# Two graph-attention layers: GpSimd gathers each group of 512 edges once, VectorE looks up its ring slot per unit

### Which function is being tuned?

```python
# layer 0: graph attention, 8 heads of 16 channels
emb = (x @ W).reshape(N, 8, 16)
s = leaky_relu(emb_src_score[src] + emb_tgt_score[dst], 0.2); e = exp(s)
out0 = segment_sum(emb[src] * (e / (segment_sum(e, dst)[dst] + 1e-16))[:, :, None], dst)
x = layernorm(x + out0 + bias)
# layer 1: attention with edge features
e = edge_attr @ We
k_j, v_j = k[src] + e, v[src] + e
logits = sum(q[dst] * k_j, -1) / 4
alpha = segment_softmax(logits, dst)
conv = segment_sum(alpha[..., None] * v_j, dst) + x @ Wskip + bskip
h = ln(conv + x) * g1 + b1
x = layernorm(x + ln(ffn(h) + h) * g2 + b2)
```

### Which lines change?

GpSimd no longer follows the units. It gathers each group once, 784 with two of padding (`GPAD`), into the slot `group % 8`, waits for the previous group's four transfers to land, and counts that in the semaphore `landed`. Tables made once (`dreg`, `free_at`) hold for each unit the slot and the number of groups that must have landed, and for each group the number of units that must be done before its slot is free. VectorE loads the first table into registers once in 8 units, waits for `landed` against a register, and reads the rows at an address from a register. GpSimd loads an entry of the second for each group, after issuing the first gather of a group. All source indices are loaded at the start of a layer and copied in pieces of 32 columns by GpSimd. In the second layer k + e goes to `ke` (2 buffers) and v + e to `ve` (4 buffers, with the column of ones set once), where both were written in place before, and a slot is free when v + e is made. The table of keys and values becomes 256 wide instead of 264.

```diff
@@ -25,7 +25,8 @@
 ROW0 = H * HC + H
 AGG = H * HC
 NODE1 = 2 * D
-KV = D + H * HC
+PACK = 16
+GPAD = -(-GROUPS // PACK) * PACK
 CODES = 7
 EDGE_ROWS = 5
 NOT_LAST = 2.0 ** 15
...
@@ -207,11 +215,30 @@
             nc.vector.tensor_scalar(k.ucol[:, :, 2], k.ucol[:, :, 1], -1.0, 2.0 * FAR, ALU.add, ALU.mult).then_inc(step, 1)
             nc.vector.tensor_copy(k.ureg[:, :, 0], grp[:, :]).then_inc(step, 1)
 
+
+
+            nc.vector.tensor_copy(grp_i[:, :], grp[:, :]).then_inc(ready, 1)
+            dve.wait_ge(ready, 1)
+            nc.vector.tensor_scalar(k.dreg[:, 0:UNITS, 0], grp_i[:, :], RING - 1, None, ALU.bitwise_and).then_inc(ready, 1)
+            nc.vector.tensor_scalar(k.dreg[:, 0:UNITS, 1], grp[:, :], 1.0, None, ALU.add).then_inc(ready, 1)
+            dve.wait_ge(counted, 4)
+            for i in range(2):
+                at = slice(i * (GPAD // 2), (i + 1) * (GPAD // 2))
+                nc.vector.tensor_tensor(free_f[:, at], k.unit_row[0:1, at], pm[i][0:1, :], ALU.add).then_inc(ready, 1)
+            nc.vector.memset(k.free_at[:, :], 1).then_inc(ready, 1)
+            nc.vector.memset(k.dreg[:, UNITS:, :], 0).then_inc(ready, 1)
+            dve.wait_ge(ready, 7)
+            nc.vector.tensor_copy(k.free_at[:, RING:GPAD], free_f[:, 0:GPAD - RING]).then_inc(ready, 1)
+
         @block.tensor
         def _(pe):
             pe.wait_ge(begun_s, 1)
             for i in range(2):
                 nc.tensor.matmul(pb[i][:, :], k.ones[0:BLOCKS, :], begun[:, i * half:(i + 1) * half],
+                                 start=True, stop=True).then_inc(counted, 1)
+            pe.wait_ge(met_s, 1)
+            for i in range(2):
+                nc.tensor.matmul(pm[i][:, :], k.ones[0:BLOCKS, :], met[:, i * (GPAD // 2):(i + 1) * (GPAD // 2)],
                                  start=True, stop=True).then_inc(counted, 1)
 
 
...
@@ -482,12 +509,11 @@
     u.p_hot = st.ps(name + "_p_hot", [P, TILES, P], BF16)
     u.p_sum = [st.ps(f"{name}_p_sum{i}", [P, H, HC]) for i in range(sum_banks)]
     u.cols_in = st.ring_sems(name + "_cols_in", RING)
-    u.gathered = st.ring_sems(name + "_gathered", RING)
     u.stored = st.ring_sems(name + "_stored", RING)
     u.ucol_in, u.rel_done, u.hot_done = st.sem(name + "_ucol_in"), st.sem(name + "_rel_done"), st.sem(name + "_hot_done")
     u.hot_mm, u.hot_t_done, u.hot_f_done = st.sem(name + "_hot_mm"), st.sem(name + "_hot_t_done"), st.sem(name + "_hot_f_done")
     u.exp_done, u.wgt_done, u.sum_mm = st.sem(name + "_exp_done"), st.sem(name + "_wgt_done"), st.sem(name + "_sum_mm")
-    u.acc_done, u.pool_passed, u.sp_passed = st.sem(name + "_acc_done"), st.sem(name + "_pool_passed"), st.sem(name + "_sp_passed")
+    u.acc_done, u.sp_passed = st.sem(name + "_acc_done"), st.sem(name + "_sp_passed")
 
 
 def unit_registers(nc, sp, k, regs, j):
...
@@ -518,25 +544,76 @@
         sp.wait_ge(u.stored[p], laps(UNITS - RING + p, p, RING, 16))
 
 
-def load_indices(nc, sp, a, u, j, p, grp, cols_read):
+def load_targets(nc, sp, a, u, j, p, grp):
     if has(j, -RING, UNITS):
-        sp.wait_ge(u.gathered[p], laps(j - RING, p, RING, 16 * TILES))
+        sp.wait_ge(u.rel_done, j - RING + 1)
         gate(sp, u.sp_passed)
-        sp.wait_ge(cols_read, j - RING + 1)
-        gate(sp, u.sp_passed)
-    sp.dma_start(u.cols[:, p, :], a["edge_cols"][bass.ds(grp, 1), :, :].rearrange("o p c -> (o p) c")).then_inc(u.cols_in[p], 16)
-
-
-def gather_rows(nc, pool, u, j, p, table, dest):
-
-
-    pool.wait_ge(u.cols_in[p], laps(j, p, RING, 16))
-    gate(pool, u.pool_passed)
-    add = {} if dest.add is None else {"compute_op": dest.add}
-    for t in range(TILES):
-        nc.gpsimd.indirect_dma_start(
-            out=dest.at(p, t), out_offset=None, in_=table,
-            in_offset=bass.IndirectOffsetOnAxis(ap=u.cols[:, p, t:t + 1], axis=0), **add).then_inc(u.gathered[p], 16)
+    sp.dma_start(u.cols[:, p, :], a["dst_cols"][bass.ds(grp, 1), :, :].rearrange("o p c -> (o p) c")).then_inc(u.cols_in[p], 16)
+
+
+class Gather:
+
+
+
+    def __init__(self, nc, st, k, a, name, table, width):
+        self.nc, self.k, self.a, self.table = nc, k, a, table
+        self.rows = st.sb(name + "_rows", [P, RING, TILES, width])
+        self.src = st.sb(name + "_src", [P, GPAD * TILES], I32)
+        self.index = st.sb(name + "_index", [P, 2, RING * TILES], I32)
+        self.src_in = st.dma_sem(name + "_src_in")
+        self.gathered = st.ring_sems(name + "_gathered", RING)
+        self.indexed, self.landed, self.passed = (st.sem(name + n) for n in ("_indexed", "_landed", "_pool_passed"))
+        self.loaded, self.free = (nc.gpsimd.alloc_register(name + n) for n in ("_loaded", "_free"))
+        self.need = [nc.vector.alloc_register(f"{name}_need{i}") for i in range(RING)]
+        self.unit = [nc.vector.alloc_register(f"{name}_unit{i}") for i in range(2 * RING)]
+
+    def load(self, eng):
+        eng.dma_start(self.src[:, :], self.a["src_cols"]).then_inc(self.src_in, 16)
+
+    def copy_index(self, first, half):
+        self.nc.gpsimd.tensor_copy(self.index[:, half, :], self.src[:, bass.ds(first * TILES, RING * TILES)]).then_inc(self.indexed, 1)
+
+    def on_pool(self, pool, units_read):
+        nc = self.nc
+        pool.wait_ge(self.src_in, 16)
+        self.copy_index(0, 0)
+
+        def step(g, p):
+            slot, half, before = p % RING, p // RING, (p - 1) % RING
+            if slot == 0:
+                pool.wait_ge(self.indexed, laps(g, 0, RING, RING) // RING if isinstance(g, int) else g // RING + 1)
+                gate(pool, self.passed)
+            if has(g, -RING, GPAD):
+                pool.wait_ge(units_read, pool.snap(self.free, min_val=1, max_val=UNITS))
+                gate(pool, self.passed)
+            for t in range(TILES):
+                nc.gpsimd.indirect_dma_start(
+                    out=self.rows[:, slot, t, :], out_offset=None, in_=self.table,
+                    in_offset=bass.IndirectOffsetOnAxis(ap=self.index[:, half, slot * TILES + t:slot * TILES + t + 1], axis=0)
+                ).then_inc(self.gathered[slot], 16)
+                if t == 0 and has(g, 1 - RING, GPAD):
+                    pool.load(self.loaded, self.k.free_at[0:1, bass.ds(g + 1, 1)])
+                    pool.reg_alu(self.free, self.loaded, 1, ALU.max)
+            if has(g, -1, GPAD):
+                pool.wait_ge(self.gathered[before], laps(g - 1, before, RING, 16 * TILES))
+                gate(pool, self.landed)
+            if slot == 0 and has(g, RING, GPAD):
+                self.copy_index(g + RING, 1 - half)
+
+        over_ring(pool, GPAD, PACK, step)
+        pool.wait_ge(self.gathered[RING - 1], GPAD // RING * 16 * TILES)
+
+    def load_units(self, dve, first):
+        dve.load(self.unit, self.k.dreg[0:1, bass.ds(first, RING), :].rearrange("a o c -> a (o c)"))
+        for i in range(RING):
+            dve.reg_alu(self.need[i], self.unit[2 * i + 1], 1, ALU.max)
+
+    def slot(self, dve, i):
+        return dve.snap(self.unit[2 * i], min_val=0, max_val=RING - 1)
+
+    def wait_landed(self, dve, i):
+        dve.wait_ge(self.landed, dve.snap(self.need[i], min_val=1, max_val=GROUPS))
+        gate(dve, self.passed)
 
 
 def unit_scalars(nc, act, k, u, j, p, last_use):
...
@@ -629,7 +700,7 @@
         def _(sp):
             def step(j, p):
                 grp, blk, old = unit_registers(nc, sp, k, regs, j)
-                load_indices(nc, sp, a, u, j, p, grp, u.rel_done)
+                load_targets(nc, sp, a, u, j, p, grp)
                 if has(j, -RING, UNITS):
                     sp.wait_ge(tgt_mm, j - RING + 1)
                     gate(sp, u.sp_passed)
...
@@ -637,18 +708,13 @@
                 if has(j, -RING, UNITS):
                     store_sums(nc, sp, u, j - RING, p, old, agg0)
 
+            gather.load(sp)
             over_ring(sp, UNITS, RING, step)
             store_last_sums(nc, sp, k, u, agg0)
 
         @block.gpsimd
         def _(pool):
-            def step(j, p):
-                if has(j, -RING, UNITS):
-                    pool.wait_ge(u.wgt_done, j - RING + 1)
-                    gate(pool, u.pool_passed)
-                gather_rows(nc, pool, u, j, p, table0, dest)
-
-            over_ring(pool, UNITS, RING, step)
+            gather.on_pool(pool, u.wgt_done)
 
         @block.vector
         def _(dve):
...
@@ -661,9 +727,12 @@
                     place_edges(nc, dve, u, s + 3, (p + 3) % RING)
                 if has(s, 1, UNITS):
                     j, q = s + 1, (p + 1) % RING
-                    dve.wait_ge(u.gathered[q], laps(j, q, RING, 16 * TILES))
+                    if q == 0:
+                        gather.load_units(dve, j)
+                    gather.wait_landed(dve, q)
                     dve.wait_ge(tgt_mm, j + 1)
-                    nc.vector.tensor_tensor(score[:, q, :].rearrange("p (t h) -> p t h", h=H), rows[:, q, :, AGG:], p_tgt[q % 2][:, :, :], ALU.add).then_inc(score_done, 1)
```

(100 more changed lines are left out.)

5 lines of the change are left out of this document (removed).

### What did one profiled run look like?

How to read it: one execution, slowest core, us unless ns; L and a number is a source line. 1 busy time by engine, 2 the same in 40 slices (tenths; PEclk the granted TensorE clock), 3 DMA queues, 4 the chain that set the end, 5 groups by cost and what they waited for, 6 DMA issues and landing times. The chain is left out here.

```text
span 10164.2 us, 287860 instructions
## 1 busy us (share of the span) xinstructions
PE 7263.9 (71%) x72056; PEld 6043.0 (59%) x72056; DVE 6631.8 (65%) x23076; ACT 3801.8 (37%) x10976; POOL 6794.6 (67%) x7189
## 2 busy tenths in 40 slices
PE   3666666666666666665688888888888888888755
PEld 2555555555555555552377777777777777777633
DVE  4444444444444444448888888888888888888776
ACT  0322222222222222220255454454445445444433
POOL 2777777777777777772477777777777777777500
PEclk6555555555555555556799999999999999999877
DMA  6333333333333333334466666666666666666511
GB/s 174 77 75 75 75 75 75 75 75 75 75 75 75 75 75 75 75 75 129 140 169 166 166 166 166 165 166 165 166 165 166 166 165 166 166 165 166 145 50 46
DMA packets 1364250, 1216.74 MB, mean 120 GB/s; under 512 B 626630, under 2 KB 1180246, under 8 KB 1363148
## 3 DMA queue, kind: packets, MB, share of 16 engines
q0 software_dynamic: 297360, 794.74, 29.5%
q1 hardware_dynamic: 1023422, 401.36, 15.3%
q10 hardware_dynamic: 42878, 15.64, 0.6%
HBM read 1020.17 MB, written 190.60 MB: 119 GB/s over the span
## 5 line engine op out<-in xcount | busy, mean ns | idle before, releaser
L537 POOL DMA_INDIRECT e_kv<-kv_table,e_cols x3520 | 3341.7, 949 | 1298.1 <-issue 1004.0
L537 POOL DMA_INDIRECT g_rows<-table,g_cols x3520 | 3339.0, 949 | 1170.4 <-issue 1071.0
L598 PE MATMUL g_p_sum<-g_wgt,g_hot_f 128*128 128x136 f32 x7040 | 1918.6, 454 | 126.7 <-DVE g_wgt L690 34.2
L598 PEld LDWEIGHTS g_p_sum<-g_wgt,g_hot_f 128*128 128x128 f32 x7040 | 1637.2, 330 | 360.4 <-DVE g_wgt L690 309.0
L666 DVE TENSOR_TENSOR g_score<-g_rows,g_p_tgt 128x32 f32<-128x32 f32 x880 | 165.4, 188 | 2471.8 <-DMA g_rows<-table,g_cols 2471.4
L571 ACT CAST g_hot_f<-g_hot 128x512 f32<-128x512 bf16 x880 | 543.7, 618 | 3088.2 <-DVE g_hot L562 3088.2
L579 PE MATMUL g_p_hot<-k_ident_b,g_hot 128*128 128x128 bf16 x3520 | 534.3, 307 | 1606.9 <-DVE g_hot L562 1606.9
L579 PEld LDWEIGHTS g_p_hot<-k_ident_b,g_hot 128*128 128x128 bf16 x3520 | 302.2, 130 | 1681.2 <-DVE g_hot L562 1681.2
L1259 PE MATMUL e_p_e<-k_we,e_attr 128*128 128x256 f32 x3520 | 1056.7, 426 | 4.5 <-DVE e_kv L1104 4.1
L1211 PE MATMUL e_p_sum<-e_wgt,e_hot_f 128*128 128x136 f32 x7040 | 999.8, 286 | 3.0 <-DVE e_wgt L1139 3.0
L1211 PEld LDWEIGHTS e_p_sum<-e_wgt,e_hot_f 128*128 128x128 f32 x7040 | 898.4, 194 | 23.2 <-DVE e_wgt L1139 3.8
(11 more groups left out here) (189 smaller groups left out, 14825.9 us busy)
## 6 DMA issues: line engine op xcount, KB each, us to landing
e_attr<-in_attr_t SPq DMA_DIRECT2D x880, 128.0 KB
e_qblk<-q_table SPq DMA_DIRECT2D x880, 96.0 KB
agg<-g_acc SPq DMA_DIRECT2D x880, 68.0 KB
agg<-e_acc SPq DMA_DIRECT2D x880, 68.0 KB
g_rows<-table,g_cols POOLq DMA_INDIRECT x3520
e_kv<-kv_table,e_cols POOLq DMA_INDIRECT x3520
g_cols<-in_edge_cols SPq DMA_DIRECT2D x880, 6.0 KB, 1.6
g_tblk<-tgt SPq DMA_DIRECT2D x880, 6.0 KB, 1.6
```

Source lines behind the costliest of these rows:

```text
L537: nc.gpsimd.indirect_dma_start(out=dest.at(p, t), out_offset=None, in_=table, in_offset=bass.IndirectOffsetOnAxis(ap=u.cols[:, p, t:t + 1] ...
L598: last = nc.tensor.matmul(u.p_sum[p % banks][:, :, :].rearrange("p h c -> p (h c)"), u.hot_f[:, p, t, :], u.wgt[:, p, t, :, :].rearrange(" ...
```

### What were the times without the change?

| what | value |
|---|---|
| time, median of 3 | 10168.53 us (10158.54 to 10177.92) |
| the profiled execution, its own time | 10165.9 us |
| its span | 10164.2 us |
| PE (TensorE) busy | 7263.9 us, 71% |
| DVE (VectorE) busy | 6631.8 us, 65% |
| ACT (ScalarE) busy | 3801.8 us, 37% |
| POOL (GpSimd) busy | 6794.6 us, 67% |
| POOL instructions | 7189 |

### What did the forecast say?

The prediction took GpSimd's gathers to bound the first layer and, early on, the second, with a unit's ring binding late in the first; 10168 - 270 (first layer) - 310 (second) + 20 (index loading) gave about 9600 us, range 9400 to 9850.

### Faster or slower?

The kernel now needs 1.6% more time.

The changed kernel takes 10333.36 us (median of 4) against 10164.46 us (median of 4): 1.0162 of the time before, 95% interval 1.0145 to 1.018. The forecast was 9600 us, in a range of 9400 to 9850.

What follows compares the result with a forecast made beforehand.

Steps and rivals of the forecast that it cites:

- the prediction's sum, 10168 - 270 - 310 + 20 us: Whole kernel: time before, less first-layer and second-layer savings, plus some 20 us for loading all source indices; about 9600 us.
- 270 us saved in the first layer: First layer: saving from gathering 784 groups instead of 880 units, after about 0.1 ms lost near the end.
- 310 us in the second: Second layer: saving from removing VectorE's row wait, with GpSimd still binding early and VectorE's new register work counted.
- 784 groups of 5.15 us: First layer: GpSimd's gathers, including 0.1 to 0.3 us per group estimated exposed for added work; 4.04 ms.
- a unit's own ring of 4.4 us: First layer, late units: sum matmuls, then VectorE's accumulate, one-hots, weights and small work; binds near the end, adding about 0.1 ms.
- the 0.48 us per unit: Second layer: VectorE's loss to late rows, 275.5 us of 3000; without it a unit takes 4.78 us, 4.2 ms in all.
- about 4.33 ms: Second layer's forecast length: 4.2 ms without row waits, plus GpSimd's 5.15 us binding early and VectorE's register work.
- VectorE's register work: Second layer: new register work on VectorE, claimed to cost 0.05 to 0.1 us per unit.
- the strongest way to slower: Both layers: register load stalls GpSimd 1.0 us per group, 4.70 ms each, kernel about 10,550 us; slower given 0.05.

Runs made afterwards that it cites:

- `e1_hint`: The changed kernel with a branch prefetch hint added at the top of VectorE's second-layer loop; 9583.76 us, 0.9391 of the kernel before.

### Why was the prediction wrong?

**The main cause.** The change put VectorE's second-layer loop at a place in the program where each jump back to its top stalls: 108 waits of 5.7 us on average, 614.2 us in all, where there were 19.3 us before. Nothing else turned the gain into a loss: with a branch prefetch hint on that one loop (an instruction at its top that names the jump back at its end) the changed kernel took 9583.76 us instead of 10333.36 us, and with the loop merely placed so that it starts at slot 0 or at slot 128, without a hint, 9582.71 and 9584.55 us. With the hint the second layer took 4496.2 us instead of 5248.6 us. The packets of the DMA queue that the page calls "instruction" come and go with these gaps: 576 of them, and 41 with the hint or at slot 0; the 535 in between are 5 of 8 KB for each of the 107 jumps back between 108 passes, and in each of ten gaps from 7071 us on two of the five start. That the engine waits there for its code is my inference from this; no view names what it waits for. The failed step is that the prediction's sum, 10168 - 270 - 310 + 20 us, put the jump back of a loop at nothing, wherever the change would move it, and its rivals had no such term either. Without the stall its 9600 us would have been only 16 us off, but by luck: it forecast 270 us saved in the first layer and 310 us in the second, and without the stall they saved 480 and 119 us. Size alone isn't enough: the kernel before, padded to about 268 instructions in that loop, took 1.0001 of its time, and its waits at the top of a pass came to 29.4 us. Why the place that the change gave it is bad wasn't found, nor whether a shorter loop would stall there too.

**That a gather per group would save GpSimd's time: right, and undersized.** The forecast for the first layer was 784 groups of 5.15 us, and 0.1 ms lost again because late units, up to 5 on 4 groups, would be held by a unit's own ring of 4.4 us: 270 us saved. Measured: 480 us. The added register load, register operation and landing wait cost GpSimd next to nothing: a gather with its idle time stayed at 1.25 us. The 4.4 us ring was an overestimate: between 3600 and 4100 us the changed kernel weighted 123 units, 4.07 us each, with GpSimd still issuing a gather every 500/411 = 1.22 us, so it was still GpSimd that set the pace. With the first layer changed alone the kernel took 9496.11 us, the fastest of all runs; 211 us of that gain came from the unchanged second layer, as the next point tells.

**That VectorE's waits for rows in the second layer came from GpSimd's pace: partly wrong.** The prediction took the 0.48 us per unit as the gather's lateness and let the change remove it. But 211 of the layer's 4615 us came from SyncE, which loads the indices: once a pass it issued nothing for 5.9 us around its own jump back, the indices were late, GpSimd waited 276.7 us for them and VectorE 442.6 us for the rows. The kernel before with a hint on SyncE's loop alone took 9961.66 us, the gap 2.5 us, the instruction packets 35 instead of 570, GpSimd's wait for indices 95.7 us and VectorE's for rows 311.6 us; the second layer took 4404.7 us, 5.005 us per unit, which is GpSimd's pace. The clue was in the trace before: GpSimd waiting for index loads while it was thought to be the limit, and 570 instruction packets.

**That the second layer would then take about 4.33 ms: wrong by 170 us, a term of the sum that was mis-sized.** Freed of the stall it took 4496.2 us, 5.11 us per unit, and VectorE set the pace, not GpSimd, which waited 536.6 us for VectorE to free slots. The mis-sized term is VectorE's register work, which the sum had at 0.05 to 0.1 us per unit. In that run VectorE stood idle for 326 us by "issue" (nothing that it waits for shows in the profile) just before the operation that takes the gathered rows, behind the new register wait and register address: 0.27 us in most units, and up to 1.7 us once a pass, at the unit where 16 registers are loaded. That is 0.37 us per unit; before the change the same operation lost 0.8 us by "issue" in the whole run. No run took the lookups out alone, so the share of each of them is not shown. So the second layer's part of the change loses even without the stalls: 4496 us against 4404 us for the old one, once neither stalls at a jump back.

**That the strongest way to slower was GpSimd stalled by its register load: it didn't happen.** The 1.0 us per group of this rival was an assumption that no row priced, and no view shows the making of descriptors by itself, so what could hide a register load wasn't shown either. GpSimd's idle time by issue in the first layer went from 1071 to 877 us for 3520 and 3136 gathers, 0.30 and 0.28 us each.

### What carries over to other kernels?

Where an engine idles for microseconds by "issue" exactly once a pass of a loop, before the body's first instruction, look at the jump before the data, and at the packets of the DMA queue that the page calls "instruction", here 576 with a stall and 41 without; a hint or a fixed place for the loop is a test of one line and may be the repair. An edit moves the code behind it on every engine whose program it lengthens or shortens: before a change is judged by its total, compare the tops of the loops in both traces, since such a stall here outweighed a gain of 480 us. And price new work on the engine that would become the limit: register loads and waits that left GpSimd's 1.25 us per gather as it was went with 0.37 us of idle time per unit on the busier VectorE.

### What was not expected of the hardware?

- In the changed kernel VectorE stood idle for 5.7 us on average at the top of a pass (108 times, at most 6.6 us); the same body elsewhere in the program showed 0.2 us (20.1 us in 107 times at slot 0). In the kernel before, SyncE's gap there was 5.9 us, about 3.5 us more than with other code ahead of the same loop (2.4 us) or with a hint (2.5 us).
- The stall came with packets on the queue that the page calls "instruction", 5 of 8 KB for each jump back (535 in 107 jumps back, with VectorE's stall and with SyncE's alike), and a branch prefetch hint ended both: 576 packets to 41, and 570 to 35.
- The body of about 270 instructions showed about 0.2 us of idle time at the top of a pass, without a hint, at both of the places where it was put on purpose (20.1 us in 107 passes and 21.8 us in 108, one of these 2.8 us).
- A wait of VectorE for a register's value, with an address from a register behind it, went with 0.27 us of idle time in most units (`e1_hint`), also in stretches in which GpSimd was ahead and waited for VectorE to free slots; on GpSimd the same kind of wait showed none beyond the 0.28 to 0.30 us between gathers.
